# Halo attention on one core: step 10 takes two units of maxima instead of three, step 12 three instead of two

## The chip, the cores and the metric

The kernel runs on one core of a Trainium2 chip. The metric is the device time of one execution in microseconds (us). The kernel before took 5713.83 us (median of 3 runs, 5702.54 to 5724.72).

## The reference

The input x is (8, 256, 96, 96) in f32: 8 images, 256 channels. The output is x plus a halo attention of the group-normalised x:

```
x = x + attention(group_norm(x, 32 groups))
q = conv1x1(x, q_weight); k, v = conv1x1(x, kv_weight)     8 heads of 32
for each 8x8 block of pixels: keys and values are the 14x14 window around it
attn = softmax(q k^T * 32**-0.5 + height and width terms of q)
out  = attn v
```

## The kernel before, in words

An image is worked through in 12 tiles, t = 0 to 11, one for each row of 8x8 blocks; the 12 tiles are written out and a loop runs over the 8 images, so there are 96 tiles. Each tile has 13 steps, s = 0 to 12, one for each column of key pixels. The order of the instructions on each engine is written out by hand, and every engine walks through the same list.

In a step, TensorE (PE) does these things in this order:

1. `scores` (L693, L700): the logits of the step, for both groups of four heads, into the banks `stb`.
2. `maxima` (L679), up to two units: q·k of the next tile, from which only the maximum is wanted (it becomes the softmax shift of that tile). A unit is 4 matmuls into one of two banks `mxb`, taken in turn: unit n has bank n % 2. VectorE (DVE) takes the maximum with one reduction (L1012). Before unit n, PE waits with `pe.wait_ge(max_done, number - 1)` until unit n - 2 has been reduced.
3. the tasks of the step from `plan`: projections for later tiles (Q, K, V; W and Z at the image's edges), position logits (B), the transposed maxima (N). K is L598, V is L610, Q is L580, B is L628, N is L639. In step 10 they are N and K, in step 11 there are none, in step 12 there is V (in tile 11 also W).
4. `maxima`, the third unit, if the step has three (`units(s, True)`: the "late" one).
5. `weigh` (L718) for both groups: the exponentials times the values, and their sums, into a bank `pvb`. It waits for the exponentials.

ScalarE (ACT) computes the exponentials (L860), then reads the tasks' banks (the f16 high parts, L817 for K, L838 for V). DVE has its own order in a step: the reductions of the first two units, the tasks' low parts (L981 for K; for V it only waits until ACT has read the bank), the reduction of the third unit, in tiles 0 to 7 after steps 4, 8 and 12 two BATCH_NORM_STATS2 for the next image's norm (L948), and after an odd step, from step 3 on, `window`: a reciprocal (L1020) and two multiplications (L1024) that finish two columns of blocks. Window 4 comes at the end of step 11, window 5 after step 12. A window waits for the `weigh` of the step before it and for the addition that GpSimd (POOL, L531) made two windows before.

SyncE (SP) issues the DMAs of q, k and b through DRAM in one written-out order. Around the change: after K's low part in step 10 it stores k (L308) and loads it in another layout (L314, three DMAs), and then, once all scores of the tile are done, loads the q of the tile that follows the one now beginning (L288, six DMAs, `load_q`). The first B task of the next tile, in its step 2, waits for the first three of these (`moved_q`).

The table `MAXIMA` says which units a step has; steps 6 to 12 have units 0 to 19 of the next tile's 24, and steps 1 and 2 of that next tile have its units 20 to 23. All 24 must be reduced before the N task of step 3.

Of the kernel before, what the change touches and what calls it, by code (L numbers as in the profile page):

```python
# [109 lines left out]
def tiles_of(m):  # L110
# [5 lines left out]

UNITS = [(m, g) for g in range(2) for m in range(6)] + [(m, g) for m in range(6, NB) for g in range(2)]
MAXIMA = {1: (0, 20, 22), 2: (0, 22, 24), 6: (1, 0, 3), 7: (1, 3, 6), 8: (1, 6, 9), 9: (1, 9, 12),
          10: (1, 12, 15), 11: (1, 15, 18), 12: (1, 18, 20)}
AHEAD = 20  # L120


# [1028 lines left out]
```

## Time and profile before

| what | value |
|---|---|
| time, median of 3 runs | 5713.83 us |
| the profiled execution's own time | 5702.48 us |
| its span | 5700.9 us |
| mean granted TensorE clock | 0.973 |
| PE busy | 4932.4 us, 87% |
| DVE busy | 3491.4 us, 61% |
| ACT busy | 2448.1 us, 43% |
| POOL busy | 2342.4 us, 41% |

Busy shares are means over the span. Matmuls are pipelined: the next one can start a little before the modelled end of the one before. A time in brackets at the end of a row of the timeline is the idle time of that engine just before the row, with what ended it.

### The profile page before, as it was taken

The numbers are of one execution on the slowest core, as the hardware profiler recorded it, in microseconds if no ns is written. First come the engines' busy times: TensorE is split into PE (matmuls) and PEld (weight loads), VectorE is DVE, ScalarE is ACT, GpSimd is POOL, SyncE is SP. The second block draws the span as 40 slices with busy tenths as digits, with TensorE's granted clock in tenths as the row PEclk, the third lists the DMA queues.
The fourth block names the chain that finished last, engine by engine and source line by source line (L and its number), as shares of the span: only waits on it lengthen the run. The fifth ranks groups of instructions, "written<-read, shape, count | busy, mean of one in ns | idle before, by whom it ended". The sixth has DMA issues, their size and how long they took to land. (4 is left out here: it accounts for less than half of the span.)

```text
span 5700.9 us, 299194 instructions
## 1 busy us (share of the span) xinstructions
PE 4932.4 (87%) x125629; PEld 3455.2 (61%) x125629; DVE 3491.4 (61%) x6214; ACT 2448.1 (43%) x5048; POOL 2342.4 (41%) x2822
## 2 busy tenths in 40 slices
PE   3898888988888888888888888898888888988887
PEld 1666656666666666666666666666666665666665
DVE  3566656666566665666656665566656665556665
ACT  1444444444444444444444444444444444444443
POOL 4334334444334343444334444434343434334443
PEclk8999999999999999999999999999999999999999
DMA  6556455555556554555555555555555555555555
GB/s 210 151 167 171 141 153 165 168 160 157 153 153 174 157 163 141 172 162 169 152 149 168 172 151 162 154 163 169 154 164 146 169 160 151 154 158 169 171 149 148
DMA packets 438447, 915.17 MB, mean 161 GB/s; under 512 B 72538, under 2 KB 282402, under 8 KB 436802
## 3 DMA queue, kind: packets, MB, share of 16 engines
q1 hardware_dynamic: 336610, 587.43, 36.0%
q0 software_dynamic: 100448, 307.89, 17.6%
q8 instruction: 1034, 16.94, 1.3%
q14 instruction: 355, 2.91, 0.2%
HBM read 573.87 MB, written 321.20 MB: 157 GB/s over the span
## 5 line engine op out<-in xcount | busy, mean ns | idle before, releaser
L860 ACT ACTIVATE prob<-stb 128x512 f32<-128x512 f32 (+1 forms) x2496 | 1277.5, 562 | 1943.9 <-PE stb L700 1941.4
L1012 DVE TENSOR_REDUCE nm<-mxb 128x2 f32<-128x448 f32 x2324 | 1355.8, 616 | 448.9 <-PE mxb L679 446.9
L531 POOL TENSOR_TENSOR ostage<-osc,ostage 128x256 f32<-128x256 f32 x576 | 419.2, 729 | 2334.6 <-DVE osc L1024 2332.3
L718 PE MATMUL pvb<-prob,ones 128*32 128x64 f32 (+1 forms) x27648 | 1073.7, 239 | 102.5 <-issue 102.3
L718 PE MATMUL pvb<-prob,vt 128*32 128x64 f32 (+1 forms) x27648 | 1097.7, 243 | 70.9 <-issue 60.0
L1020 DVE RECIPROCAL rr<-pvb 128x256 f32<-128x256 f32 x576 | 1005.7, 1746 | 49.8 <-DVEq L994 19.4
L679 PE MATMUL mxb<-ks,qs 128*64 128x256 f16 x9296 | 785.5, 280 | 220.5 <-DVE nm L1012 177.6
L700 PE MATMUL stb<-qs,ks 128*64 128x128 f16 (+1 forms) x19968 | 786.7, 221 | 116.0 <-issue 115.9
L718 PEld LDWEIGHTS pvb<-prob,vt 128*32 128x32 f32 x27648 | 687.2, 112 | 287.9 <-issue 237.3
L700 PEld LDWEIGHTS stb<-qs,ks 128*64 128x64 f16 x19968 | 580.6, 111 | 396.0 <-issue 373.0
L718 PEld LDWEIGHTS pvb<-prob,ones 128*32 128x32 f32 x27648 | 740.5, 111 | 109.5 <-issue 108.6
L679 PEld LDWEIGHTS mxb<-ks,qs 128*64 128x64 f16 x9296 | 420.9, 111 | 390.7 <-DVE nm L1012 311.0
L981 DVE TENSOR_TENSOR knat<-proj,knat 128x448 f16<-128x448 f32 (+1 forms) x392 | 230.4, 588 | 677.4 <-ACT knat L817 677.3
L610 PE MATMUL proj<-w_hl,xs 128*128 128x256 f16 x4440 | 565.8, 277 | 12.8 <-issue 12.6
L628 PE MATMUL proj<-qs,r_hl 96*32 96x48 f16 x24832 | 470.6, 228 | 98.4 <-issue 67.3
L598 PE MATMUL proj<-xs,w_hl 128*128 128x448 f16 (+2 forms) x2460 | 530.5, 354 | 24.8 <-POOLq L469 16.6
L693 PE MATMUL stb<-bl,bhot 33*64 33x512 f16 (+1 forms) x4992 | 499.3, 388 | 32.4 <-issue 30.6
L838 ACT ACTIVATE vt<-proj 64x512 f32<-64x512 f32 x636 | 376.4, 592 | 327.6 <-PE proj L610 320.7
L628 PEld LDWEIGHTS proj<-qs,r_hl 96*32 96x32 f16 x24832 | 358.2, 103 | 261.9 <-issue 221.1
L580 PE MATMUL proj<-xs,w_hl 128*128 128x104 f16 (+2 forms) x4116 | 495.0, 269 | 24.4 <-issue 20.0
L998 DVE SCALAR_TENSOR_TENSOR qnat<-proj,masks,qnat 128x384 f16<-128x384 f32 x388 | 239.7, 618 | 409.5 <-ACT qnat L847 401.2
L975 DVE TENSOR_TENSOR qnat<-proj,qnat 128x240 f16<-128x240 f32 (+1 forms) x784 | 268.1, 385 | 361.8 <-ACT qnat L811 361.5
(62 smaller groups left out, 4474.1 us busy)
## 6 DMA issues: line engine op xcount, KB each, us to landing
ks<-k_mem SPq DMA_DIRECT2D x588, 208.0 KB, 4.0
qs<-q_mem SPq DMA_DIRECT2D x582, 192.0 KB, 4.8
k_mem<-knat SPq DMA_DIRECT2D x196, 416.0 KB
ostage<-in_x POOLq DMA_DIRECT2D x392, 192.0 KB
q_mem<-qnat SPq DMA_DIRECT2D x196, 384.0 KB, 2.7
b_mem<-qnat SPq DMA_DIRECT2D x194, 384.0 KB, 4.3
schunk<-in_x POOLq DMA_DIRECT2D x384, 192.0 KB
out_x<-ostage POOLq DMA_DIRECT2D x384, 192.0 KB, 2.8
```

What stands on the lines that cost most here:

```text
L531: nc.gpsimd.tensor_tensor(here, osc[:, w % 2], here, ALU.add).then_inc(res_done, 1)
L580: mm = nc.tensor.matmul(o[:, :, c:c + c1], w_hl[:, 0, ws, h, P * g:P * g + P], xs[:, xslot(u), ms, h, :, c0 % NQ:c0 % NQ + c1], start=(n = ...
L598: mm = nc.tensor.matmul(bank[:, 0:cols], w_hl[:, 1, ws, h, P * g:P * g + P], px, start=(n == 0), stop=(n == 5))
L610: mm = nc.tensor.matmul(bank[:, CH * i:CH * i + CH], px, w_hl[:, 2, ws, h, :], start=(n == 0), stop=(n == 5))
L628: mm = nc.tensor.matmul(o, r_hl[:, which, :], q, start=(cls == 0), stop=(cls == 2 * BLOCK - 1), skip_group_check=True)
L679: mm = nc.tensor.matmul(o, qs[:, t % 2, h, NQ * m:NQ * m + NQ], tiles, start=True, stop=True, skip_group_check=True)
L693: nc.tensor.matmul(o[g][64 * half:64 * half + 64], bhot[64 * g:64 * g + DH + 1, m % 2, 64 * half:64 * half + 64], bl[64 * g:64 * g + DH + ...
L700: mm = nc.tensor.matmul(o[g][64 * half:64 * half + 64, h].rearrange("p r q -> p (r q)"), ks[:, GH * g + h, slot, NQ * m:NQ * m + NQ], qs[: ...
L718: mm = nc.tensor.matmul(o, v, prob[:, g, h].rearrange("p r q -> p (r q)")[:, c0:c0 + n], start=(blk == m and m % 2 == 0 and g == 0 and kin ...
L860: nc.scalar.activation(prob[:, g, :, r0:r0 + n, :], stb[g][:].rearrange("p (h r q) -> p h r q", h=GH, r=2)[:, :, r0:r0 + n, :], ACT.Exp).t ...
L1012: nc.vector.tensor_reduce(nm[:, m // 6, 2 * g:2 * g + 2, m % 6], windows, axis=AX.XY, op=ALU.max, negate=True).then_inc(max_done, 1)
L1020: nc.vector.reciprocal(rr[:], bank[:, 256:512]).then_inc(dve_step, 1)
```

## The change

The units of step 10, 11 and 12 are cut differently. Step 10 had units 12, 13 and, late, 14; it now has 12 and 13. Step 11 had 15, 16 and, late, 17; it now has 14, 15 and, late, 16. Step 12 had 18 and 19; it now has 17, 18 and, late, 19. All engines read the same table, so PE's matmuls and DVE's reductions move together. Nothing else is changed.

```
 MAXIMA = {1: (0, 20, 22), 2: (0, 22, 24), 6: (1, 0, 3), 7: (1, 3, 6), 8: (1, 6, 9), 9: (1, 9, 12),
-          10: (1, 12, 15), 11: (1, 15, 18), 12: (1, 18, 20)}
+          10: (1, 12, 14), 11: (1, 14, 17), 12: (1, 17, 20)}
```

## Rows read from the trace of the kernel before

**Rows 1.** Waits of the whole span: engine, line, releaser: total us, times, longest.
```profile
PE mxb L679 <- DVE nm L1012: 177.6, 256, 1.1
PE pvb L718 <- issue: 162.3, 126, 3.7
PE stb L700 <- issue: 115.9, 82, 3.7
POOL ostage L531 <- DVE osc L1024: 2332.3, 411, 54.8
```

**Rows 2.** Timeline of PE, step 10 of one tile to step 0: start, us.
```profile
2499.49 0.41 PE L693 MATMUL stb<-bl,bhot 33*64 33x512 f16 x4
...
2500.95 1.14 PE L598 MATMUL proj<-xs,w_hl 128*128 128x384 f16 x6
2502.94 0.41 PE L679 MATMUL mxb<-ks,qs 128*64 128x256 f16 x4 [0.85 <-DVE nm L1012]
2503.28 0.32 PE L718 MATMUL pvb<-prob,vt 128*32 128x64 f32 x8
...
2504.31 0.41 PE L693 MATMUL stb<-bl,bhot 33*64 33x512 f16 x4
...
2505.12 0.60 PE L679 MATMUL mxb<-ks,qs 128*64 128x256 f16 x8
2506.23 0.41 PE L679 MATMUL mxb<-ks,qs 128*64 128x256 f16 x4 [0.51 <-DVE nm L1012]
...
2507.58 0.30 PE L693 MATMUL stb<-bl,bhot 33*64 33x256 f16 x4
...
2508.62 1.48 PE L610 MATMUL proj<-w_hl,xs 128*128 128x256 f16 x12
2510.04 0.32 PE L718 MATMUL pvb<-prob,vt 128*32 128x64 f32 x8
...
2510.62 0.30 PE L693 MATMUL stb<-bl,bhot 33*64 33x256 f16 x4
```

**Rows 3.** Timeline of PE, steps 10 and 11: first tile, last tile.
```profile
197.17 0.41 PE L679 MATMUL mxb<-ks,qs 128*64 128x256 f16 x4 [0.85 <-DVE nm L1012]
...
5674.92 0.41 PE L679 MATMUL mxb<-ks,qs 128*64 128x256 f16 x4 [0.51 <-DVE nm L1012]
```

**Rows 4.** Timeline of DVE, the stretch of rows 2.
```profile
2502.27 1.14 DVE L1012 TENSOR_REDUCE nm<-mxb 128x2 f32<-128x448 f32 x2
2503.33 0.54 DVE L981 TENSOR_TENSOR knat<-proj,knat 128x384 f16<-128x384 f32 x1
...
2505.55 1.76 DVE L1012 TENSOR_REDUCE nm<-mxb 128x2 f32<-128x448 f32 x3 [1.14 <-PE mxb L679]
2507.22 1.75 DVE L1020 RECIPROCAL rr<-pvb 128x256 f32<-128x256 f32 x1
...
2509.48 1.15 DVE L1012 TENSOR_REDUCE nm<-mxb 128x2 f32<-128x448 f32 x2
2511.55 1.02 DVE L948 BATCH_NORM_STATS2 bst<-schunk 128x6 f32<-128x384 f32 x2 [0.92 <-ACT vt L838]
2512.49 1.74 DVE L1020 RECIPROCAL rr<-pvb 128x256 f32<-128x256 f32 x1
```

**Rows 5.** Timeline of ACT, step 12 of the tile of rows 2.
```profile
2510.14 1.19 ACT L838 ACTIVATE vt<-proj 64x512 f32<-64x512 f32 x2 [1.32 <-PE proj L610]
```

**Rows 6.** SP timeline, the page's DMA issues, PE timeline: from load_q to B.
```profile
2510.40 2.69 SPq L288 DMA_DIRECT2D qs<-q_mem  x6
...
qs<-q_mem SPq DMA_DIRECT2D x582, 192.0 KB, 4.8
...
2517.67 1.12 PE L628 MATMUL proj<-qs,r_hl 96*32 96x48 f16 x64
```

**Rows 7.** SP and PE timelines around the start of a tile 11.
```profile
2853.47 3.75 SPq L288 DMA_DIRECT2D qs<-q_mem  x6
...
2860.75 1.14 PE L628 MATMUL proj<-qs,r_hl 96*32 96x48 f16 x64 [0.81 <-ACT knat L817]
```

## The prediction, made before the change was run

> **What bounds the kernel now.** I read the waits first, then the timeline of PE across one tile, then DVE and ACT over the same stretch, then SP. PE is the engine on which the time lies, since it is hardly ever without work; so the question is which of its idle moments the change touches. The waits [rows 1] show two kinds. PE's maxima wait for DVE's reductions, 177.6 us in 256 waits, and several lines wait on "issue", 162.3 us before L718 and 115.9 before L700, in which nothing in the kernel is awaited. The change can only move the first kind directly.
>
> The timeline of PE [rows 2] shows where it lies. In step 10 (from 2499.49) the third unit, 14, stands behind K. K starts at 2500.95 and ends at 2502.09; unit 14 starts at 2502.94, after 0.85 idle. In step 11 (from 2504.31) the late unit, 17, starts at 2506.23 after 0.51 idle. Step 12 (from 2507.58) has no wait. The same two values stand in the first and in the last tile [rows 3], so I count the pattern in all 96 tiles: 96 x (0.85 + 0.51) = 131 of the 177.6 us, and 192 of the 256 waits. The other 64 lie outside steps 10 to 12.
>
> Why unit 14 waits is in DVE's timeline [rows 4]. It needs the bank of unit 12. DVE was busy with window 3 until it could reduce 12 and 13, from 2502.27 to 2503.41: one reduction is about 0.6, so unit 12 is reduced at 2502.88 and unit 14 starts 0.06 later.
>
> **Step 10: what goes.** PE is ready for whatever follows K about 0.06 before K's modelled end (as V, 2508.62 + 1.48 = 2510.10, is followed at 2510.04 [rows 2]): at 2502.03. Today `weigh` starts at 2503.28. Without unit 14 it starts at 2502.03, which is 1.25 us earlier: 0.91 is the wait and 0.34 the unit itself (2502.94 to 2503.28). The exponentials it needs belong to the scores at the step's start and are long done. Nothing else in step 10 waits for unit 14.
>
> **Step 11: the same picture, 1.25 earlier.** It begins at 2503.06. Units 14 and 15 start at 2503.87 (2505.12 - 1.25). Their banks must be free: 12 and 13 are reduced at 2503.41, which is in time. DVE can begin reducing 14 at 2504.30, since K's low part ends at 2503.87 (2503.33 + 0.54) [rows 4]. So three reductions run from 2504.30 as they ran from 2505.55, and the late unit, now 16, waits for unit 14 as 17 waited for 15: 0.51 again, start at 2504.98. The wait of step 11 stays. Window 4 follows the three reductions at 2505.97 instead of 2507.22, if nothing else holds it. It also needs `weigh` of step 10, over at 2503.06, and POOL's additions. POOL waits for DVE for 2332.3 us in all [rows 1], so it is not late.
>
> **Step 12: what comes.** It begins at 2506.33. Its first two units and V are issued as before, and PE is ready for the third unit, 19, at 2510.04 - 1.25 = 2508.79. Unit 19 needs the bank of unit 17. DVE reduces 17 right behind window 4: the first reduction behind window 4 starts at 2509.48 today, so at 2508.23, ends at 2508.84, and unit 19 starts at 2508.90. That is a new wait of 0.11 us, nearly hidden behind V. The unit itself costs 0.34 again. `weigh` of step 12 starts at 2509.24 instead of 2510.04.
>
> Net for a tile: 1.25 - 0.34 - 0.11 = 0.80 us. This is a wait that is removed because the work it needs (a bank that DVE frees only after window 3) is no longer asked for straight behind K; in step 12 the same kind of wait is met by V's 1.4 us.
>
> **What is queued behind the late unit on DVE.** In step 12 the reduction of 19 stands behind V's entry in DVE's list, which waits for ACT to read the bank. ACT reads it from 2510.14 to 2511.33 [rows 5], 1.25 earlier after the change: to 2510.08. DVE went on 0.22 later (2511.55), so 19 is reduced from 2510.30; one more 0.54 (the spacing of two reductions: 1.15 - 0.61) and L948 starts at 2510.84, and window 5 at 2511.78 (0.94 behind L948 [rows 4]). That is 0.71 earlier than 2512.49, while PE is 0.80 earlier: DVE stands 0.09 closer to PE at the start of the next tile. Units 20 to 23 in steps 1 and 2 follow it and wait for nothing today; I price the 0.09 at nothing, and at 0.09 x 64 tiles = 6 us if there is no slack at all.
>
> **What comes no earlier.** K's low part does not move, so neither do k's store and load, nor `load_q` behind them on SP, issued from 2510.40 over 2.69 us [rows 6]. Against PE they come 0.80 later. The first B of the next tile needs the first three of the six: issued by about 2511.7, and with the median 4.8 us to landing that is 2516.5. B starts at 2517.67; 0.80 earlier is 2516.87. By this the load is 0.4 us early still. If it is not, every tile gives back what it is late. In tile 11 it is late already: `load_q` is issued from 2853.47 and takes 3.75 us to issue, and B idles 0.81 [rows 7]. The row names ACT as the releaser, but ACT's part there is one of an earlier bank; I take it to be this load. So what tile 10 wins is lost in step 2 of tile 11: I count nothing for the 8 tiles 10.
>
> **Issue.** The code's idle moments on "issue" [rows 1] have no row that says what fixes their end. If they are fetches of instructions that lie behind the same burst of DMAs as `load_q`, some of them end at a time that does not move. Bounds: nothing, and all 0.80 us in a third of the tiles, 32 x 0.80 = 26 us. I take 6, nearer to nothing, because most of these stalls lie in later steps than 0 and 1. The Trainium skill, "Runtime: NRT & Kernel Launch", section "Instruction fetch mechanics", says that an engine's next 16 KiB of instructions are fetched while it works through the present ones, so that crossing a block costs almost nothing. By that rule this term is 0 and the time 5642 us; the 162.3 and 115.9 us on issue speak for more than almost nothing, if they are fetches.
>
> **Sum.** Tiles 0 to 9: 80 x 0.80 = 64.0. Tiles 10: 0. Tiles 11: unit 19 stands behind V and W there, so there is no wait in step 12: 8 x 0.91 = 7.3. Together 71.3, less 6 for issue: 65 us. The profiled execution took 5702.5, which gives 5637; it was at the fast end of the runs shown, 11.4 below their median 5713.8. Against the median I predict 5713.8 - 65 = 5648 us, 1.1% less. A measurement of this kernel tells about 0.5% (28.6 us) from no change.
>
> **The rivals.**
> (A) The forecast: 5648 us.
> (B) Given back at the start of the next tile, where `load_q` or an instruction fetch decides. For it: 0.4 us of room in a sum with a median in it, the full DMA engines that a burst of nine loads means, and tile 11, where it happens. Against: only tile 11 idles before its first B. Priced at half the gain: 5680 us; at all of it, 5714.
> (C) Slower, by one mechanism: window 4 does not come earlier. Then unit 17 is reduced when 18 was, 2509.48 to 2510.09, unit 19 starts at 2510.15 and `weigh` at 2510.49, 0.45 later than now: 96 x 0.45 = 43 us, 5757. It decides from the point at which window 4 comes later than 2506.77 (0.80 of shift used up). Against it: the reductions of the three units, which stand right before window 4 in DVE's row, are the only thing it visibly waits for.
> (D) More: the 0.11 wait is met by V entirely, issue gives nothing back, and tile 10 keeps its share: 96 x 0.91 = 87 us, 5626.
> (E) The wait of step 11 grows, because unit 14 now waits behind K's low part. For it: 0.43 us only lie between K's low part's end (2503.87) and the start of the reduction (2504.30). If ACT is late with K by more, each us is paid. With 0.4 more per tile it halves the gain: 5686.
>
> **How the numbers follow.** A 0.68, B 0.15 (0.11 half, 0.04 all), C 0.04, D 0.08, E 0.05. For 8 in 10 the range takes A with its bounds (0 to 26 us for issue, 6 for DVE), D, and the better half of B: 5624 to 5680. Faster by over 0.5% (below 5685): A, D, half of B, half of E: 0.90. Within 0.5%: 0.06. Slower: 0.04.
>
> **What would show it.** In PE's timeline step 10 has only the eight matmuls of L679 and no idle time before `weigh`; step 11 keeps 0.5 before its late unit; step 12 has a late unit behind L610 with at most 0.1 idle. The step lengths become 3.57, 3.27 and 3.49 from 4.82, 3.27 and 3.04. The total of L679's waits for DVE falls from 177.6 to about 100 us (81.6 go, about 4 come). L628 in step 2 of tile 11 idles about 1.6 instead of 0.81. Window 4 at its old time would show (C); idle time before the first L628 of many tiles would show (B). The prediction is wrong if step 12 waits more than 0.9 us, or if the waits on issue grow by more than 26 us.

## The result: 5685 us, half of the gain that was forecast

The changed kernel takes 5684.8 us (median of 20 runs), the kernel before 5720.0 us (20 runs): a ratio of 0.9944, 95% interval 0.9931 to 0.9958. By that ratio it is 32 us less, where about 65 were forecast, and the time lies outside the stated range of 5624 to 5680 us. The profiled execution of the changed kernel spans 5691.7 us.

The timeline of PE over the steps 10 to 12 of the same tile, to set against [rows 2]:

```profile
2500.92 0.41 PE L693 MATMUL stb<-bl,bhot 33*64 33x512 f16 x4
...
2502.39 1.14 PE L598 MATMUL proj<-xs,w_hl 128*128 128x384 f16 x6
2503.84 0.32 PE L718 MATMUL pvb<-prob,vt 128*32 128x64 f32 x8 [0.32 <-DVE osc L1024]
...
2504.87 0.41 PE L693 MATMUL stb<-bl,bhot 33*64 33x512 f16 x4
...
2506.79 0.41 PE L679 MATMUL mxb<-ks,qs 128*64 128x256 f16 x4 [0.50 <-DVE nm L1012]
...
2508.14 0.30 PE L693 MATMUL stb<-bl,bhot 33*64 33x256 f16 x4
...
2509.19 1.48 PE L610 MATMUL proj<-w_hl,xs 128*128 128x256 f16 x12
2510.72 0.41 PE L679 MATMUL mxb<-ks,qs 128*64 128x256 f16 x4
2511.05 0.32 PE L718 MATMUL pvb<-prob,vt 128*32 128x64 f32 x8
...
2511.64 0.30 PE L693 MATMUL stb<-bl,bhot 33*64 33x256 f16 x4
```

Unit 14 is gone from step 10, step 11 keeps its 0.5 us before the late unit, and unit 19 starts 0.05 behind V's modelled end. All of this is as forecast. (In the mean of the eight tiles 3, step 12 takes 3.85 us in place of the 3.50 of the other tiles, since unit 19 waits 0.4 us there.) What was not forecast is 0.32 us of idle time before `weigh` (L718) in step 10. Its releaser is L1024, the last multiplication of window 3. DVE's timeline, against [rows 4]:

```profile
2501.45 1.74 DVE L1020 RECIPROCAL rr<-pvb 128x256 f32<-128x256 f32 x1
2503.30 0.49 DVE L1024 TENSOR_TENSOR osc<-pvb,rr 128x128 f32<-128x128 f32 x2
2503.70 1.15 DVE L1012 TENSOR_REDUCE nm<-mxb 128x2 f32<-128x448 f32 x2
...
2507.78 1.75 DVE L1020 RECIPROCAL rr<-pvb 128x256 f32<-128x256 f32 x1
```

Window 3 ends at 2503.79 and `weigh` starts 0.05 later. In the code this is `pe.wait_ge(win_done, window + (m // 2 + 1))` in `weigh`: in an even step it starts a `pvb` bank anew, and the window that last read that bank must be done. Before the change the wait was met, because PE stood idle 0.85 us before unit 14 for a reduction that comes behind the same window. The waits of the whole span, for all tiles, to set against [rows 1]:

```profile
PE pvb L718 <- issue: 158.2, 132, 3.7
PE stb L700 <- issue: 109.9, 84, 3.2
PE mxb L679 <- DVE nm L1012: 102.6, 170, 2.4
PE pvb L718 <- DVE osc L1024: 32.0, 100, 0.6
```

The maxima's waits fall from 177.6 to 102.6 (about 100 was forecast), and the wait for window 3's multiplication takes 32.0 us in 100 waits, where the kernel before had 2.0 us in 3.

**Lengths of the steps.** A second effect shows only in sums over all tiles. The table gives mean us per tile, each step measured from its first matmul of L693 to that of the next step (the last step of all to PE's end), over all 96 tiles of each profile. "0 to 9, adjusted" adds (median of the runs less the profiled execution's time) / 96, since one execution can lie 20 us off its median. "Ratio" is to the kernel before on the same chip. Two profiles of the same kernel differ by up to 0.2 in this column (before 46.3 and 46.5, changed 46.3 and 46.5, e1 46.8 and 46.7), so a difference of 0.2 between two kernels tells nothing.

| kernel | 10 | 11 | 12 | sum | step 1 | 2 to 5 | 0 to 9, adjusted | ratio |
|---|---|---|---|---|---|---|---|---|
| before | 4.83 | 3.27 | 3.42 | 11.52 | 2.72 | 21.9 | 46.3 | 1 |
| before, again (f1) | 4.83 | 3.27 | 3.42 | 11.52 | 2.75 | 22.2 | 46.5 | 0.9996 |
| e2 | 4.48 | 3.29 | 3.42 | 11.20 | 2.66 | 22.3 | 46.4 | 0.9934 |
| changed | 3.96 | 3.27 | 3.90 | 11.13 | 3.24 | 21.5 | 46.3 | 0.9944 |
| changed, again (e5) | 3.95 | 3.27 | 3.91 | 11.13 | 3.34 | 21.8 | 46.5 | 0.9950 |
| e1 | 3.63 | 3.27 | 3.92 | 10.82 | 3.10 | 22.1 | 46.8 | 0.9923 |
| f2 (e1 again) | 3.63 | 3.27 | 3.92 | 10.81 | 3.13 | 22.0 | 46.7 | 0.9922 |
| e3 | 4.83 | 2.57 | 4.03 | 11.43 | 3.79 | 21.3 | 46.8 | 1.0036 |
| e4 | 3.95 | 3.27 | 5.36 | 12.58 | 3.24 | 21.7 | 46.5 | 1.0172 |
| f3 | 3.95 | 3.27 | 3.94 | 11.15 | 3.27 | 22.3 | 46.8 | 0.9992 |
| f4 | 3.63 | 2.93 | 3.82 | 10.38 | 3.40 | 22.2 | 47.1 | 0.9920 |
| g1 | 3.95 | 3.27 | 3.92 | 11.14 | 2.94 | 21.1 | 45.7 | 0.9830 |
| g2 | 3.63 | 3.27 | 3.92 | 10.82 | 2.97 | 21.3 | 45.7 | 0.9749 |
| g3 | 3.95 | 3.27 | 3.77 | 10.99 | 2.61 | 22.1 | 46.3 | 0.9884 |
| g4 | 3.63 | 3.27 | 3.78 | 10.68 | 2.65 | 22.5 | 46.6 | 0.9885 |
| h1 | 3.95 | 3.27 | 3.77 | 11.00 | 2.62 | 22.7 | 46.8 | 0.9975 |
| h2 | 3.62 | 3.27 | 3.80 | 10.70 | 2.68 | 22.8 | 47.0 | 0.9958 |

Steps 10 to 12 lost 0.39 us, 37 us in 96 tiles, in line with what the runs show (32 us, interval 24 to 39). Beside it step 1 is 0.5 to 0.6 us longer and steps 2 to 5 together are 0.4 us shorter.

### The profile page after: what moved, and what is told of

It reads as the page before. It is cut to its first block and busy times, and to the rows that moved or that the text cites. A ratio compares the mean times of both kernels' runs of the same rounds, so it can differ in the third digit from the quotient of the medians.

```text
span 5691.7 us, 299194 instructions
## 1 busy us (share of the span) xinstructions
PE 4956.3 (87%) x125629; PEld 3465.6 (61%) x125629; DVE 3488.5 (61%) x6214; ACT 2450.8 (43%) x5048; POOL 2347.5 (41%) x2822
## 3 DMA queue, kind: packets, MB, share of 16 engines
q8 instruction: 1034, 16.94, 1.3%
q14 instruction: 355, 2.91, 0.2%
## 5 line engine op out<-in xcount | busy, mean ns | idle before, releaser
L718 PE MATMUL pvb<-prob,vt 128*32 128x64 f32 (+1 forms) x27648 | 1100.2, 243 | 101.0 <-issue 60.2
L718 PE MATMUL pvb<-prob,ones 128*32 128x64 f32 (+1 forms) x27648 | 1078.5, 239 | 98.3 <-issue 98.0
L679 PE MATMUL mxb<-ks,qs 128*64 128x256 f16 x9296 | 793.6, 281 | 165.3 <-DVE nm L1012 102.6
L718 PEld LDWEIGHTS pvb<-prob,vt 128*32 128x32 f32 x27648 | 691.0, 112 | 331.2 <-issue 220.3
L718 PEld LDWEIGHTS pvb<-prob,ones 128*32 128x32 f32 x27648 | 743.4, 111 | 109.8 <-issue 108.9
L693 PE MATMUL stb<-bl,bhot 33*64 33x512 f16 (+1 forms) x4992 | 502.4, 389 | 45.6 <-issue 43.6
L628 PE MATMUL proj<-qs,r_hl 96*32 96x48 f16 x24832 | 465.4, 228 | 87.2 <-issue 60.3
L628 PEld LDWEIGHTS proj<-qs,r_hl 96*32 96x32 f16 x24832 | 357.2, 103 | 248.5 <-issue 212.6
```

The costliest lines, as they stand in the source:

```text
L628: mm = nc.tensor.matmul(o, r_hl[:, which, :], q, start=(cls == 0), stop=(cls == 2 * BLOCK - 1), skip_group_check=True)
L679: mm = nc.tensor.matmul(o, qs[:, t % 2, h, NQ * m:NQ * m + NQ], tiles, start=True, stop=True, skip_group_check=True)
L693: nc.tensor.matmul(o[g][64 * half:64 * half + 64], bhot[64 * g:64 * g + DH + 1, m % 2, 64 * half:64 * half + 64], bl[64 * g:64 * g + DH + ...
L718: mm = nc.tensor.matmul(o, v, prob[:, g, h].rearrange("p r q -> p (r q)")[:, c0:c0 + n], start=(blk == m and m % 2 == 0 and g == 0 and kin ...
```

## The experiments

**Is it window 3?** e1 (and again f2) is the changed kernel, e2 the kernel before, with one edit in DVE's list:

```
-                        for ahead, unit in units(s, False):
+                        for ahead, unit in units(s, False) + (units(s, True) if s == 9 else []):
...
-                        for ahead, unit in units(s, True):
+                        for ahead, unit in ([] if s == 9 else units(s, True)):
```

> The changed kernel, with one change on VectorE alone: in step 9 the reduction of the third unit (11) comes before Q's low part instead of after it, so that window 3 can begin about 0.32 us earlier (the reduction fits into 0.59 us in which VectorE idles). Theory W: what the forecast missed is that weigh of step 10 waits for window 3 (the bank pvb that it starts anew), 0.38 us in each tile. Then this wait falls to about 0.06 us, step 10 from 3.95 to about 3.63 us, and the time by 0.32 x 96 = 31 us: about 0.989 of the kernel before. Rival F: the missing half is given back at the start of the next tile (load_q, waits on issue). Then the time stays at 0.994 though step 10 gets shorter, and the steps 0 to 2 get longer by as much.

> The kernel before with the same change on VectorE in step 9 and nothing else. Theory W: unit 12 is reduced 0.32 us earlier, since it stands behind window 3, so unit 14's wait in step 10 falls from 0.85 to about 0.53 us and the time by 31 us, 0.9946 of the kernel before: both kernels are held in step 10 by the end of window 3, the one through its unit 14, the other through weigh. Rival F: no more than a few us.

> The changed kernel with unit 11 reduced ahead of Q's low part in step 9, again, beside the kernel before on the same chip. The rows of step 10 to 12 give 0.31 us more than the changed kernel, 30 us, so 0.989 if all of it reaches the end. The first run gave 0.9923. If the start of the next tile takes part of it (0.2 us per tile), 0.992 to 0.993 again.

e2 gave 0.9934 (0.9913 to 0.9956); theory W, that `weigh` waits for window 3, had 0.9946. e1 gave 0.9923 (0.9893 to 0.9953) and f2 0.9922 (0.9906 to 0.9938). PE's timeline in f2, steps 9 to 10, and DVE's:

```profile
2501.40 1.14 PE L598 MATMUL proj<-xs,w_hl 128*128 128x384 f16 x6
2502.51 0.32 PE L718 MATMUL pvb<-prob,vt 128*32 128x64 f32 x8
```
```profile
2499.04 0.63 DVE L1012 TENSOR_REDUCE nm<-mxb 128x2 f32<-128x448 f32 x1 [0.24 <-PE mxb L679]
2499.58 0.67 DVE L975 TENSOR_TENSOR qnat<-proj,qnat 128x240 f16<-128x240 f32 x2
2500.12 1.74 DVE L1020 RECIPROCAL rr<-pvb 128x256 f32<-128x256 f32 x1
2501.97 0.49 DVE L1024 TENSOR_TENSOR osc<-pvb,rr 128x128 f32<-128x128 f32 x2
```

`weigh` now starts 0.03 before K's modelled end. Window 3 was the cause of the wait: moving it alone moves step 10 from 3.95 to 3.63 in the changed kernel and from 4.83 to 4.48 in the one before. But in e1 and f2 the 30 us of these steps came out as 12 to 16 (by the intervals, anything from nothing to about 30): steps 0 to 9 take 46.7 and 46.8 where the changed kernel takes 46.3 and 46.5. Theory W is right on the cause and too high on the price; rival F, that the next tile gives it back, is right on part of the price.

**Is step 12's bookkeeping right?** e3 takes the unit out of step 11; e4 issues all three units of step 12 ahead of V.

```
e3:  -          10: (1, 12, 14), 11: (1, 14, 17), 12: (1, 17, 20)}
     +          10: (1, 12, 15), 11: (1, 15, 17), 12: (1, 17, 20)}
e4:  +    first = b if s == 12 else min(a + 2, b)
     -    return [(ahead, k) for k in (range(a + 2, b) if late else range(a, min(a + 2, b)))]
     +    return [(ahead, k) for k in (range(first, b) if late else range(a, first))]
```

> The unit is taken out of step 11 instead of step 10: step 10 has units 12 to 14, step 11 has 15 and 16, step 12 has 17 to 19. By the bookkeeping of the forecast with the measured rows: step 10 stays at 4.82, step 11 shortens by 0.92 (wait 0.51 and the unit), step 12 grows by 0.34 for the unit and about 0.43 for a wait on unit 17's reduction, since window 4 starts 0.6 us earlier only while TensorE is 0.92 earlier. Net 0.15 x 96 = 14 us, 0.9975 of the kernel before. Rival (a wait taken out counts in full and V covers the late unit of step 12): 0.58 x 96 = 56 us, 0.990.

> The changed kernel, but all three units of step 12 stand before V, so nothing covers the wait for unit 17's reduction, which stands behind window 4. From the changed kernel's rows TensorE is ready 1.53 us before that reduction's end is known: weigh of step 12 comes 1.42 us later than in the changed kernel, 96 x 1.42 = 136 us, 1.018 of the kernel before. If the next tile's steps take part of a shift back (rival F, both ways), clearly less than 136 us.

e4 gave 1.0172 (1.0137 to 1.0206): step 12 grew by 1.45 to 5.36, and 1.45 x 96 = 139 us against about 130 measured (0.0228 of 5720). V really covers that wait, and a delay in step 12 reaches the end nearly whole. In e3 the last steps together took 11.43, 0.09 less than before where 0.15 was computed (step 11 fell by 0.70, not 0.92, and step 12 grew by 0.61, not 0.77). But the time rose to 1.0036 (1.0015 to 1.0058): a miss of both numbers. Its step 1 takes 3.79, a whole us more than before. So something in step 1 answers to there being a late unit in step 12, not to how early PE arrives there: e2 comes nearly as much earlier as the changed kernel (0.32 against 0.39), and its step 1 is no longer than before (2.66).

**What is late in step 1?** PE's timeline in step 1 of a tile 3, changed kernel, first; then the unchanged kernel before in its second profile (f1).

```profile
2400.48 0.41 PE L693 MATMUL stb<-bl,bhot 33*64 33x512 f16 x4
2400.82 0.47 PE L700 MATMUL stb<-qs,ks 128*64 128x128 f16 x9
2404.53 0.41 PE L700 MATMUL stb<-qs,ks 128*64 128x128 f16 x7 [3.24 <-issue]
```
```profile
2417.41 0.41 PE L693 MATMUL stb<-bl,bhot 33*64 33x512 f16 x4
2417.75 1.02 PE L700 MATMUL stb<-qs,ks 128*64 128x128 f16 x16
```

PE stops in the middle of 16 equal matmuls that wait for nothing in the kernel. In the kernel before the same 16 take 1.02 us here where they take 0.64 in a step without a stop, so a short stop stands there too. In the changed kernel such stops stand in step 1 of tiles 1, 3, 5, 6, 8 and 10, each in 4 to 6 of the 8 loops (first profile). The kernel before has them in tile 6, in all 8 loops, and in 2 of the tiles 3. What the changed kernel adds is the other tiles. The page's DMA part has a queue that carries instructions:

```profile
q8 instruction: 1034, 16.94, 1.3%
```

That is about 16,384 bytes a packet. PE's 251,258 matmuls and weight loads come to 243 for each of the 1034 packets, with its waits and increments on top. In the DMA view of two stretches, from 1 us before the same tile 3 to 1 us after its start, and from there 3 us on, the kernel before has its packet in the first stretch, the changed kernel in the second only. First the first stretch, before and changed, then the second stretch, changed:

```profile
q1 hardware_dynamic: 298, 0.43, 98.8%
q8 instruction: 1, 0.02, 4.1%
```
```profile
q1 hardware_dynamic: 315, 0.46, 101.1%
...
q1 hardware_dynamic: 531, 0.73, 105.9%
q8 instruction: 1, 0.02, 2.7%
```

q1 is SP's queue, here with the loads of k and q, which fill all 16 DMA engines; the other rows are of the same stretches.

One tile could be an accident, so here are the starts of q8's packets in all the tiles 1, 3, 8 and 10 (32 of them), in us from the tile's start, read from the packets' records in the traces. The packet taken is the first from 2.5 us ahead of the tile's start to 4.5 us behind it.

| kernel | lowest | median | highest | over 1.0 us late |
|---|---|---|---|---|
| before | -1.0 | -0.4 | 0.2 | 0 of 32 |
| e2 | -1.1 | -0.4 | 0.4 | 0 |
| changed | -2.0 | 1.4 | 3.7 | 25 |
| e3 | 1.3 | 2.3 | 4.4 | 32 |
| g1 | -1.9 | 1.2 | 2.3 | 26 |
| g3 | -1.9 | -1.0 | 0.0 | 0 |

And the stops go with these packets. PE's idle times on issue of over 0.5 us (279 before, 291 changed) end a median of 1.42 us after the end of such a packet, nine in ten of them less than 1.6 us after it, in both kernels.

The edit of f3 puts about half a packet of instructions (128) ahead of PE's loop; f1 and e5 are the two kernels unchanged.

```
f3:  +            for _ in range(128):
     +                pe.sem_inc(passed_pe, 1)
```

> The changed kernel with 128 semaphore increments that nobody waits for at the start of TensorE's program, ahead of the loop: half a block of 256 instructions, so that every block border inside the tiles falls elsewhere. If the waits on issue are instruction blocks that come late, they move: the idle time in step 1 of tiles 1, 3, 5, 8 and 10 goes to other tiles, and the total time stays within 0.5% of the changed kernel (0.990 to 0.999 of the kernel before). If the stalls have another cause (the banks, the exponentials), they stay in those tiles. The 128 instructions themselves cost under 10 us once.

> The kernel before, unchanged, for a second profile of it. Theory R (relocation): what the waits on issue lose in step 1 of the changed kernel they save in steps 2 to 5, so that the steps 0 to 9 together take the same in both kernels. Then this profile's steps 0 to 9, set against its own median, are 46.4 to 46.6 us per tile, with step 1 at 2.7 as in the first profile, and steps 2 to 5 at 22.2 or more. Theory P (loss): steps 0 to 9 are at 46.1 as in the first profile of the kernel before, 0.3 less than in the changed kernel.

> The changed kernel unchanged, on the chip of the runs beside it, as their measure: 0.9944 of the kernel before. Theory P (the fetch of TensorE's instructions at a tile's start has come to lie in the burst of load_k and load_q): its trace shows again over 0.4 us idle per tile in step 1, against 0.12 in the kernel before.

In f3 the stops in step 1 stand in tiles 2, 4, 7, 9 and 11, and tile 3 has none. The trace has one q8 packet more, 1035. Step 1 of a tile 2 in f3, then of the tile 3 behind it (lines are 2 higher):

```profile
2354.81 0.47 PE L702 MATMUL stb<-qs,ks 128*64 128x128 f16 x9
2356.87 0.41 PE L702 MATMUL stb<-qs,ks 128*64 128x128 f16 x7 [1.59 <-issue]
...
2412.22 0.64 PE L702 MATMUL stb<-qs,ks 128*64 128x128 f16 x16
```

The stops go with the place in the instruction stream and end behind a q8 packet, so they are blocks of instructions that come late. The total was 0.9992 (0.9977 to 1.0007), just outside what was expected: where the borders fall in the tiles cost 0.4 to 0.5% here, nearly as much as the change gained. f1 and e5 favour theory R, that step 1's loss is saved again in steps 2 to 5: steps 0 to 9 take 46.5 in both, with step 1 at 2.75 and 3.34. The Trainium skill, "Runtime: NRT & Kernel Launch", section "Instruction fetch mechanics", has blocks of 16 KiB, which the packets here agree with, and has the crossing of a block mostly hidden; here PE's idle time put down to issue is 425 and 450 us in the two profiles of the kernel before and 432 and 456 in those of the changed one, 7 to 8% of the span, so here it is not.

**What makes the block late, and what takes the gain back?** Two theories: the bytes of `load_q` ahead of it (B), or a late request, because PE's sequencer (the part that hands PE its instructions) stands at unit 19's wait between V and `weigh` (T). First attempts moved three of the six loads, then others carried a quarter of the columns, or took the wait away:

```
e6, e7, e8 (SP):                      -  for g in range(GROUPS):
                                      -      load_q(nxt, g, q0 + 16 * (t + 2))
                                      +  load_q(nxt, 0, q0 + 16 * (t + 2))
                                         store_shift(1, p0 + at(t, ("N", 0, 1)))
                                      +  load_q(nxt, 1, q0 + 16 * (t + 2))
g1, g2 (SP), in the loop over g:      -  load_q(nxt, g, q0 + 16 * (t + 2))
                                      +  load_q(nxt, g, q0 + 16 * (t + 2), 3 * NQ)
g3, g4 (PE):  no late unit of step 12 ahead of weigh, and behind both groups of weigh
                                      +  for ahead, unit in (units(s, True) if s == 12 else []):
                                      +      maxima((t + ahead) % NB, unit, m0 + (24 * t + 24 * ahead + unit))
h1, h2 (SP), with g3 and g4:          -  for g in range(GROUPS):
                                      -      load_q(nxt, g, q0 + 16 * (t + 2))
                                      +  load_q(nxt, 0, q0 + 16 * (t + 2))
                                         ...
                                      +  sp.wait_ge(st_done, s0 + (t * STEPS + 7))
                                      +  load_q(nxt, 1, q0 + 16 * (t + 2))
```

> The changed kernel with the three q loads of group 1 moved on SyncE behind the store of the shift in step 3; only those of group 0 stay at the tile's start. Theory P: part of the unearned gain is lost because a block of TensorE's instructions is fetched behind the burst of nine loads; with three loads fewer the burst is about 2 us shorter, step 1 idles under 0.2 us per tile instead of 0.54, steps 0 to 2 together get 0.3 us or more shorter, and the time falls by about 30 us against the changed kernel: 0.989 of the kernel before. Rival (the waits on issue have nothing to do with the loads): no change against the changed kernel.

> The same move of three loads in the kernel before. Theory P: there the fetch at the start of most tiles comes ahead of the q loads, step 1 idles 0.12 us only, so less is to be won than in the changed kernel: 0 to 20 us, from step 2; ratio 0.9965 to 1. Rival: it wins as much in both.

> The changed kernel with both edits: unit 11 reduced ahead of Q's low part in step 9 (31 us by the rows of step 10) and the q loads of group 1 later. If the two are independent and the step 10 gain is no longer given back in steps 1 and 2: 0.989 less 0.0054, so 0.984 of the kernel before. If the gain in step 10 is given back whatever the loads do: 0.989.

These three failed as improvements: 1.0392, 1.0442 and 1.0328. The loads came too late for B in step 4: PE waited 315 to 354 us in all before L628 for the loads of `qs` from `q_mem`. Step 1 kept its 0.5 us idle in e6, step 2 fell from 6.12 (e5) to 5.54, and in the kernel before from 6.21 (f1) to 5.45: moving these three loads helps step 2 in either kernel, and not step 1.

> The changed kernel, with the six q loads at a tile's start carrying a quarter of their columns (the other columns keep old values; q is wrong in them, the work on the engines is the same). Theory B (burst): the instruction block that TensorE lacks in step 1 waits in the DMA engines behind the bytes of load_q. Then step 1 idles under 0.25 us per tile in place of 0.56, and steps 0 to 9 get shorter by 0.5 us or more: 0.985 of the kernel before or less. Theory T (trigger): the block is asked for late, because TensorE's sequencer stands at unit 19's wait. Then step 1 keeps its 0.5 us or nearly so.

> The same with unit 11 reduced ahead of Q's low part. With the full loads this edit gained 0.31 us per tile in steps 10 to 12 and lost about 0.2 in steps 0 to 9. Theory B: with a quarter of the bytes nothing is left that takes it back, so this kernel is 25 to 30 us below the one beside it. If the give-back has nothing to do with the q loads, 5 to 15 us.

g1 gave 0.9830 (0.9808 to 0.9852) and g2 0.9749 (0.9725 to 0.9774). Both leave q wrong in the columns that are not loaded; they are there to be timed. Steps 0 to 9 fell by 0.6 to 0.9 us in g1, and PE's idle time on issue from 432 and 456 to 374 us. The edit of e1 is now worth 28 us by the medians (5631.7 to 5603.3), 46 by the ratios, with 5 runs of each kernel; its steps show 31. So with fewer bytes at the start of a tile that gain is no longer taken back, though its size is not well measured. Step 1, though, kept 0.33 of its 0.54 to 0.58 us idle, and the packets of the table above are as late as in the changed kernel (median 1.2 against 1.4): a quarter of the bytes does not make the block come at its old place.

> The changed kernel, with TensorE issuing unit 19 at the end of step 12, behind both groups of weigh, in place of between V and weigh. VectorE's order stays. Unit 17 is long reduced by then, so the wait of 0.11 goes. Theory T: TensorE's sequencer is no longer held between V and weigh, asks for the next block earlier, and step 1 idles about 0.15 us as in the kernel before; the total falls 10 us by the wait, and up to 20 more. Theory B alone: step 1 keeps 0.5 us, the total falls by 0 to 10 us.

> The same with unit 11 reduced ahead of Q's low part: steps 10 to 12 at 10.7 us. Theory T: step 1 under 0.25 us idle and the 0.31 of step 10 arrives: 0.987 of the kernel before. Otherwise 0.990 to 0.992, as f2.

g3 gave 0.9884 (0.9864 to 0.9903), 5671.6 us. Step 1 fell to 2.61 with 0.04 idle, below the 0.15 that theory T had. But steps 2 to 5 rose from 21.5 and 21.8 to 22.1, so that steps 0 to 9 take 46.3 as before; the step lengths show 13 us of the gain in step 12 and not clearly where the rest lies. PE's timeline of g3, step 12 of the tile behind which step 0 begins, and the DMA view of the first of the two stretches at tile 3:

```profile
2498.67 1.49 PE L610 MATMUL proj<-w_hl,xs 128*128 128x256 f16 x12
2500.08 0.32 PE L718 MATMUL pvb<-prob,vt 128*32 128x64 f32 x8
...
2500.67 0.41 PE L679 MATMUL mxb<-ks,qs 128*64 128x256 f16 x4
2501.01 0.30 PE L693 MATMUL stb<-bl,bhot 33*64 33x256 f16 x4
```
```profile
q1 hardware_dynamic: 345, 0.50, 103.2%
q8 instruction: 1, 0.02, 3.8%
```

The instruction packet is back in the first stretch, with q1 as full as ever, and in all 32 tiles of the table above it starts before the tile does. That the request comes earlier is read from the packet; the request itself is in no row. Nor do the runs tell unit 19's wait from its place: g3 moves the instructions together with the wait. g4, with the edit of e1 too, gave 0.9885 (0.9862 to 0.9908): 30 us fewer in step 10 and as many more in steps 0 to 9. The 31 us of e1's edit did not arrive; the 0.987 that T promised lies inside the interval, but g4 is no faster than g3.

> The changed kernel with unit 19 behind weigh of step 12, and on SyncE the three q loads of group 1 once the scores of step 2 are done (5 us into the tile) in place of at its start. In e6 the same loads after the N task of step 3 saved 0.6 us in step 2 but cost 3.3 us in step 4, since they landed too late. Issued at 5 us they should land by 11, ahead of B in step 4 at 16. If the bytes at the tile's start are what holds the instruction blocks: steps 2 and 3 get 0.3 to 0.6 us shorter and the time 30 to 50 us below the kernel with unit 19 last (0.9884): 0.980 to 0.983. If the bytes only collide with other blocks in steps 2 and 3: 0.986 to 0.990.

> The same with unit 11 reduced ahead of Q's low part as well. With all loads at the tile's start this edit was worth nothing here (0.9885 against 0.9884), with a quarter of the bytes 28 us. If moving half of the bytes frees the start, it is worth 15 to 30 us: 0.976 to 0.980; if not, as the kernel beside it.

h1 gave 0.9975 (0.9957 to 0.9994) and h2 0.9958 (0.9941 to 0.9974), both slower than g3; h1 is outside both ranges that were expected, and h2 did about as the kernel beside it. Step 3 takes 5.27 in place of 4.77, step 5 5.98 in place of 5.61, and PE's idle time on issue in these two steps grew by 0.5 us a tile together: loads moved to 5 us into the tile hold up blocks there.

**A second cost: the clock.** Idle time is not all of it. After some of the long stops PE's matmuls are slower for a while. In the kernel before, PE stood idle 3.01 us until 2531.21; the stretch behind it has a mean granted clock of 0.56, and 16 matmuls that elsewhere take 0.64 us take 1.07:

```profile
2531.20:2535.00 3.80, 3.79 (x34) 1.84 (x34) 1.02 (x2) 1.08 (x2) 3.61 (x3) 0.56 0.73 179
2532.15 1.07 PE L700 MATMUL stb<-qs,ks 128*64 128x128 f16 x16
```

The mean granted clock of the profiled executions is 0.973 and 0.971 for the kernel before, 0.971 twice for the changed one, 0.969 in g3, 0.967 in g4, but 0.961 in h1 and 0.957 in h2. An estimate of the price is half of PE's busy time while the granted clock was 0.5: 115 and 125 us before, 126 and 126 changed, 124 in g3, 144 in g4, 168 in h1 and 197 in h2. So of the 52 us between g3 and h1 a large part is clock, and "given back in steps 0 to 9" means idle time and slower matmuls together; the runs do not separate them.

**A version that uses every cover.** f4 has e1's edit, the late unit of step 11 between the two groups of `weigh`, and window 4 on DVE behind the first two reductions of step 12. Both are taken out of their old places:

```
PE:   +  for ahead, unit in (units(s, True) if s == 11 and g else []):
      +      maxima((t + ahead) % NB, unit, m0 + (24 * t + 24 * ahead + unit))
         weigh(t, s, g, s0 + (STEPS * t + 2 * s + g), w0 + WINDOWS * t)
DVE:  +  if s == 12:
      +      window(4, w0 + (WINDOWS * t + 4), s0 + (STEPS * t + 22), d0 + (WINDOWS * t + 4))
```

> The changed kernel with three edits: unit 11 reduced ahead of Q's low part (0.31 us per tile); the late unit of step 11 issued by TensorE between the two groups of weigh, which covers its wait of 0.51 (0.46 us); and window 4 on VectorE behind the reductions of units 17 and 18, since otherwise unit 19 would wait for window 4 and the 0.46 would be lost there (0.11 more). By rows 0.88 us x 96 = 84 us below the changed kernel, steps 10 to 12 at 10.2 us in place of 11.13: 0.980. Against it: window 5 comes 0.6 us later against TensorE, so units 22 and 23 wait in step 2 of tiles 0 to 7 (up to 0.6 x 64 = 38 us), and the start of the next tile may take 20 us: 0.980 to 0.990.

It gave 0.9920 (0.9898 to 0.9942). Steps 10 to 12 take 10.38, 1.14 less than before, and PE's waits for reductions fell to 49 us. The time of the last steps was won, and all beyond some 0.5 us was lost again in steps 0 to 9 (47.1 in place of 46.3 to 46.5), where idle time on issue rose: 483 us in the whole span, the highest of the kernels measured. That is above the 0.980 to 0.990 that were expected. The best kernel of the series with the whole of q is g3: 0.9884, against 0.9944 and 0.9950 for the changed kernel.

## Why the forecast was wrong, point by point

- **Step 10, what goes (1.25 us): wrong, and the step that failed.** "The exponentials it needs belong to the scores at the step's start and are long done. Nothing else in step 10 waits for unit 14." `weigh` has a second condition, `win_done`, that I named for none of the even steps but that is met 0.37 us after PE is ready. 0.88 us went, not 1.25; 0.37 x 96 = 36 us, which is all that was missing. The rows to see it stood in the trace of the kernel before. PE would be ready at 2502.03, and window 3 ends at 2501.86 + 0.49 = 2502.35:

```profile
2501.86 0.49 DVE L1024 TENSOR_TENSOR osc<-pvb,rr 128x128 f32<-128x128 f32 x2
```

- **Step 11: right.** 3.27 before and after, the late unit idle 0.50.
- **Step 12: right, but for tile 3.** 0.46 more in a tile without W (3.04 to 3.50), forecast 0.45; tile 3 takes 0.35 more than that. e4 shows that V's cover is real and what it hides.
- **DVE behind the late unit: right.** Unit 19's reduction, L948 and window 5 follow as worked out: window 5 starts 1.94 after step 0 (2513.58 less 2511.64), forecast 1.96, before 1.87. Units 22 and 23 do not wait.
- **What comes no earlier, `load_q` against the first B: wrong.** `load_q` was to come 0.80 us later against PE. In the tile of the rows it is issued 0.22 us ahead of the tile's start before (2510.40 against 2510.62) and 0.10 ahead after (2511.54 against 2511.64), though PE reached that start 0.4 us sooner. In the tiles 11 it even comes earlier: 1.9 and 2.0 us behind the tile's start in the two profiles of the kernel before, 0.6 and 0.7 in those of the changed one (means of the 8 tiles). So B, which was to idle 1.6 us there, waits less: the sum of L628's waits other than on issue in that step is 5.5 and 6.0 us over the 8 tiles before, 2.4 and 4.2 after. That k's store and load do not move was an assumption; why `load_q` comes earlier there is open.
- **Issue, 6 us with bounds 0 and 26: not wrong for this kernel, wrong as a picture.** The sum of steps 0 to 9 is the same in both, as well as the profiles tell (46.3 and 46.5 in each), and PE's idle time on issue grew by about 7 us. But inside it a stall of 0.5 us a tile was newly made in step 1, which goes with the late unit of step 12 (g3), and 0.4 of it came back in shorter steps 2 to 5. And had the window's wait not been there, the 65 us would still have been too much: e1 has nearly the step lengths of the forecast (3.63, 3.27, and 3.92 with the tiles that have W), and its ratio gives 44 us, f2's 45, not 65 to 71.
- **The rivals.** (B) described what happens once step 10 is shorter by a further 0.32. (C) did not occur: window 4 starts 2.91 behind the start of step 11 in both kernels. (D) and (E) did not occur: the gain was smaller than forecast, and the wait of step 11 stayed at 0.50.

## What to carry to other kernels

When a wait is removed, list every condition of the instruction that now comes first, by the code, and find in the trace when each is met: a condition that was never seen as a wait can stand just behind the one removed. A wait placed late in an engine's stream may also hold back the instructions that come next. Here the same unit cost 0.1 us of waiting behind V and made step 1 about 0.5 us longer, and neither when it was issued after `weigh`; most of the 0.5 came back in shorter steps 2 to 5, though. A gain ahead of a stretch that is bound by transfers may be given back there; taking the bytes away in an experiment shows whether it is. And compare the granted clock of two profiles before a difference is put down to waits alone.

## What the runs showed that I had not expected

- Where PE's block borders fall can be worth 0.4 to 0.5%: f3 adds 128 instructions once, outside the loop, and takes 0.9992 in place of 0.9944 to 0.9950.
- With the q loads at a quarter of their columns the kernel is about 70 us faster (0.983 against 0.995), though hardly any instruction in the kernel before waited for those loads. PE waited 2.1 us for them in all. With fewer bytes its idle time on issue is 58 to 82 us less, so their bytes cost time by holding up instructions.
- Part of a stop comes back: in e3 step 1 is 1.0 us longer and steps 2 to 5 are 0.6 to 0.9 shorter.
- The end of a stop follows the end of an instruction packet by 1.42 us (median).
- Still open: whether TensorE's sequencer asks for a block when it passes a given instruction (g3 agrees with that, no row shows it), why steps 2 to 5 get shorter when step 1 gets longer, and why `load_q` comes earlier in tile 11.
